# An audio tower on one core: token weights mixed right behind their load, and the work of the opening put into another order

## The chip, the cores and the metric

The kernel runs on one core of one Trainium2 chip. Each of the core's engines works through its own queue in order: TensorE (PE in the profile; PEld are its weight loads), VectorE (DVE), ScalarE (ACT), GpSimd (POOL) and SyncE (SP, which issues most DMAs). They wait for each other on semaphores that the kernel sets by hand. The metric is the device time in microseconds of the whole kernel.

## The reference

Sixteen sequences of 375 x 256 go through one layer. All of it is computed in float32.

```python
# x (16, 375, 256); three shifted copies side by side, then a linear map
x = jnp.concatenate([input[:, o:o + t_out] for o in (0, 3, 6)], axis=-1)
h = jnp.einsum('btd,od->bto', x, W) + b                          # 369 tokens
# gated recurrence on the normalised h
gi = jnp.einsum('ntc,hc->nth', layernorm(h), Wi)
gate, u = jnp.split(gi, 2, axis=-1)                               # 384 each
u = causal_depthwise_conv4(u) + conv_b
fg = jnp.einsum('nth,gh->ntg', u, Wg) + bg
forget, inp = jnp.split(fg, 2, axis=-1)
alpha = jnp.exp(-8.0 * softplus(forget_base) * sigmoid(forget))
beta = jnp.sqrt(1.0 - alpha ** 2 + 1e-06)
state = scan(lambda s, a, x: a * s + x, alpha, beta * sigmoid(inp) * u)
h = h + jnp.einsum('nth,ch->ntc', gelu(gate) * state, Wo)
# feed-forward with weights reduced to their sign times a mean magnitude
g = gelu(jnp.einsum('bsd,hd->bsh', layernorm(h), alpha1 * sign(w1)) + b1)   # 1024
out = h + jnp.einsum('bsh,dh->bsd', g, alpha2 * sign(w2)) + b2
```

## The kernel before

Products in float32 are made of a high and a low part (float32r): each operand is rounded by a copy on ScalarE (`_h`), the rest is formed by a subtraction on VectorE or POOL (`_l`), and TensorE adds three products (two where one side is a sign). `split_product` (L1225) issues them all, so in the profile nearly every matmul has this line, and the tile names tell them apart. A sequence has 369 tokens: three tiles of 123, or 369 columns.

TensorE's stages for sequence n, by the names of the code: A(n) the token map, transposes of the normalised h, B(n) the map to gate and u, C_forget(n) and C_input(n) the forget and input gates, D(n) the output map of the recurrence, transposes of the second norm, E(n) and F(n) the two feed-forward maps. The body of the loop over i (`body`, 16 times on each engine) works on several sequences at once: TensorE does C(i), A(i+1), E(i-1), B(i+1), D(i), F(i-1). The first two bodies (i = 0 and 1) are written out by hand and differ from the others. Sequences 0, 1 and 2 use the token weights as they are. From sequence 3 (`DIRECT`) on the token map is made of five products in place of nine: x is turned into five differences (`x_differences`, `x_differences_late` on POOL, `x_combine` on VectorE), and the weights into five mixtures `gw_h`, `gw_l`. The outer two mixtures are scaled copies (`outer_weights`), the inner three come from `mix_weights` on VectorE (five instructions into `tok_sum`, `tok_mix` and `tok_r1`), are rounded by `inner_weights` on ScalarE and get their low parts from `mixed_low` on VectorE.

In the kernel before, the raw token weights are loaded into the staging area of the first feed-forward weights (`stage_a`, part of `sums`), which w1T then overwrites; SyncE therefore waits for the token weights' high and low parts before it issues w1T and woT. The mixing comes late, in body 1: POOL adds high and low parts together again (`tok_sums`, L413), and VectorE mixes behind `u_low` of body 1 (L888 to L897), followed by `mixed_low` (L904) and `add_att(1)` (L1030).

Each engine's order in the opening, before the change:

- VectorE: splits of the token weights (`lo_part`, L821), `add_tok(0)` (L836, L839), `moments` (L914 to L924), `wg_low(0)` (L1047), `norm` (xn, L932), then the convolution (`conv_by_chunk`, L953), `u_low` (L973), `input_term` (L978), `scale_input` (L991), `recur` (L998), `gated` (L1006), `y_low` (L1012). For sequences 0 and 1, `gated`, `y_part` and `y_low` each take all three chunks of 128 channels at once; from sequence 2 on they take two and one.
- POOL: `split_x(0)`, `split_x(1)` (L383), wi_l (L496), `rsqrt` (L419), `wg_low(1)`, `wg_low(2)`, `rsqrt`, `fold_w1` (L484), `fold_w2` (L476, waits for `input_term(0)`), `split_x(2)`, then in body 1 `residual(0, 0)` (L436), `rsqrt`, `tok_sums`, `rsqrt` of sequence 2, the five differences of x(3) (L392 to L400).
- ScalarE: high parts of x and the weights (`hi_part`, L523), signs (L528), magnitudes (L534), `last_tap` (L590), `u_parts` (L606), `gate_gelu` (L598), `gates_tanh` (L617), `xa_parts` (L581), `decays` (table load L630, exponentials L633, square, logarithm and exponential for beta, L644 to L651), `y_part` (L683).
- TensorE: `busy` (warming products), A(0), A(1) tiles 0 and 1, transposes (L1297), A(1) tile 2, B(0); body 0: C_forget(0), transposes, C_input(0) and B(1) in turns; body 1: C_forget(1), C_input(1), the sums for alpha1 and alpha2 (L1536, L1539), A(2) tile 0, D(0), A(2) tiles 1 and 2, transposes of sequence 0's second norm, E(0) with the transposes of sequence 2 inside, B(2), D(1), F(0).

`add_att(0)`, the second norm of sequence 0 and `xb_low(0)` lie between D(0) and E(0) on VectorE; E(0) is the first feed-forward product.

## Time and profile before

| | |
|---|---|
| median of 3 runs | 608.65 us (608.42 to 608.80) |
| the profiled execution | 608.72 us |
| its span | 606.9 us |
| TensorE (PE) busy | 581.8 us, 96% |
| VectorE (DVE) busy | 524.4 us, 86% |
| ScalarE (ACT) busy | 443.2 us, 73% |
| POOL busy | 203.8 us, 34% |

The profile is of one execution; its own time is 0.07 us from the median, and 1.8 us of it lie outside the span. A busy share is an average over the whole span: what a stage is worth is read from the stage, by the time that an engine stood idle there and by what ended the wait.

### The profile page before, as it was taken

What the parts mean: (1) busy time and instruction counts of PE and PEld (TensorE: products, weight loads), DVE (VectorE), ACT (ScalarE), POOL (GpSimd) and SP (SyncE); (2) the same over time, 40 slices, a digit from 0 to 9 for tenths busy, and PEclk for the clock granted to TensorE, in tenths of its full rate; (3) what the DMA queues carried; (4) which work ended last, traced back from release to release, by engine and by line L of the source; (5) the groups of instructions that cost most, each with busy time, mean ns of one, the idle gap of its engine ahead of it and who ended that gap; (6) DMA issues with size and microseconds to landing.
All of it is one profiled execution on the core that took longest, in us unless ns stands there. A gap on an engine that the chain in (4) does not pass through costs nothing.

```text
span 606.9 us, 10462 instructions
## 1 busy us (share of the span) xinstructions
PE 581.8 (96%) x3976; PEld 575.5 (95%) x3976; DVE 524.4 (86%) x1132; ACT 443.2 (73%) x659; POOL 203.8 (34%) x200
## 2 busy tenths in 40 slices
PE   8999699799999999999999999999999999999895
PEld 8989689799999999999999999999999999999785
DVE  4876889898898989899898989999898989978764
ACT  4687665785959687795959688695959778694842
POOL 4414442507043351606143251605234250401140
PEclk9999979899999999999999999999999999999989
DMA  8400000100101010000101010010101000000001
GB/s 320 147 1 27 0 1 1 31 20 2 52 1 50 1 41 12 21 30 3 50 2 52 1 37 14 4 49 1 51 2 50 3 14 14 5 22 1 27 1 50
DMA packets 5918, 18.38 MB, mean 30 GB/s; under 512 B 582, under 2 KB 951, under 8 KB 5484
## 3 DMA queue, kind: packets, MB, share of 16 engines
q1 hardware_dynamic: 5580, 17.43, 8.6%
q8 instruction: 31, 0.51, 0.3%
q10 hardware_dynamic: 288, 0.28, 0.2%
q14 instruction: 19, 0.16, 0.1%
HBM read 11.67 MB, written 6.05 MB: 29 GB/s over the span
## 4 chain that ended last, share of the span: by engine, by line
PE 69%; DVE 11%; issue 10%; ACT 6%; POOL 2%; DMA 1%; SPq 0%; ACTq 0%; DVEq 0%; POOLq 0%
PE ps L1225 66%; PE ps L1297 3%; DVE uc L953 2%; DVE xn L932 1%; DMA sums<-wtokT 1%; DVE state L998 1%; POOL rstd L419 1%; ACT g_h L668 1%; DVE state L1006 1%; ACT decay L633 1%; DVE state L991 1%; POOL v_l L405 1%; DVE g_l L1023 1%; ACT state L617 0%; DVE state L978 0%
## 5 line engine op out<-in xcount | busy, mean ns | idle before, releaser
L405 POOL TENSOR_TENSOR v_l<-v,v_h 128x1230 fp32r<-128x1230 f32 x13 | 44.4, 3416 | 213.1 <-ACT v_h L548 213.1
L1225 PE MATMUL ps<-u_h,wg_h 128*128 128x370 f32 x288 | 97.9, 340 | 1.1 <-DVE u_l L973 1.1
L1225 PE MATMUL ps<-u_l,wg_h 128*128 128x370 f32 x288 | 96.0, 333 | 0.0
L1225 PE MATMUL ps<-u_h,wg_l 128*128 128x370 f32 x288 | 95.8, 333 | 0.0
L1225 PE MATMUL ps<-xb_h,w_sign 128*128 128x370 f32 x256 | 87.8, 343 | 2.3 <-DVE xb_l L984 2.2
L1225 PE MATMUL ps<-w_sign,g_l 128*123 128x256 f32 x384 | 89.3, 281 | 0.0
L1225 PE MATMUL ps<-w_sign,g_h 128*123 128x256 f32 x384 | 89.1, 281 | 0.0
L1225 PE MATMUL ps<-xb_l,w_sign 128*128 128x370 f32 x256 | 86.3, 337 | 0.0
L953 DVE SCALAR_TENSOR_TENSOR uc<-ps,par,uc 128x368 f32<-128x368 f32 (+2 forms) x144 | 77.0, 593 | 2.0 <-ACT uc L590 1.6
L659 ACT ACTIVATE g<-ps,par,alpha 128x369 f32<-128x369 f32 x128 | 75.2, 695 | 2.3 <-PE ps L1225 2.2
L1225 PEld LDWEIGHTS ps<-w_sign,g_l 128*123 128x123 f32 x384 | 69.2, 184 | 0.0
L1225 PEld LDWEIGHTS ps<-w_sign,g_h 128*123 128x123 f32 x384 | 69.2, 184 | 0.0
L1225 PE MATMUL ps<-xa_h,wi_h 128*128 128x370 f32 x192 | 63.9, 333 | 0.7 <-DVE xa_l L938 0.7
L1225 PE MATMUL ps<-xa_h,wi_l 128*128 128x370 f32 x192 | 63.8, 332 | 0.0
L1225 PE MATMUL ps<-xa_l,wi_h 128*128 128x370 f32 x192 | 63.4, 330 | 0.0
L617 ACT ACTIVATE decay<-ps,half_bg 128x369 f32<-128x369 f32 x48 | 26.7, 570 | 49.6 <-PE ps L1225 49.6
L1023 DVE TENSOR_TENSOR g_l<-g,g_h 128x738 fp32r<-128x738 f32 (+1 forms) x36 | 54.7, 1522 | 3.9 <-ACT g_h L668 3.7
L606 ACT ACTIVATE u_h<-uc 128x369 fp32r<-128x369 f32 x48 | 23.2, 513 | 47.5 <-DVE uc L953 47.4
L419 POOL TENSOR_TENSOR rstd<-var_eps,mhalf 123x3 f32<-123x3 f32 (+2 forms) x33 | 29.1, 883 | 81.8 <-DVE var_eps L924 81.8
L1225 PEld LDWEIGHTS ps<-u_h,wg_h 128*128 128x128 f32 x288 | 54.6, 190 | 1.6 <-issue 1.0
L1225 PEld LDWEIGHTS ps<-u_l,wg_h 128*128 128x128 f32 x288 | 54.8, 190 | 0.0
L1225 PEld LDWEIGHTS ps<-u_h,wg_l 128*128 128x128 f32 x288 | 54.7, 190 | 0.0
(174 smaller groups left out, 1639.5 us busy)
## 6 DMA issues: line engine op xcount, KB each, us to landing
x_raw<-xT SPq DMA_DIRECT2D x16, 375.0 KB, 8.9
out<-sums SPq DMA_DIRECT2D x15, 369.0 KB
g<-wgT SPq DMA_DIRECT2D x1, 1152.0 KB, 10.7
sums<-w1T SPq DMA_DIRECT2D x1, 1024.0 KB, 6.2
g<-w2T SPq DMA_DIRECT2D x1, 1024.0 KB, 4.8
sums<-wtokT SPq DMA_DIRECT2D x2, 384.0 KB, 6.4
uc<-wiT SPq DMA_DIRECT2D x1, 768.0 KB, 8.5
beta<-woT SPq DMA_DIRECT2D x1, 384.0 KB, 7.6
```

The costliest lines, as they stand in the source:

```text
L405: pool.tensor_tensor(v_l[:, :, :, :].rearrange("p j k t -> p (j k t)"), v[:, :, :, :].rearrange("p j k t -> p (j k t)"), raw(v_h[:, :, :, ...
L419: pool.tensor_tensor(rstd[which][0:TT, tiles], var_eps[which][0:TT, tiles], mhalf[0:TT, tiles], ALU.pow).then_inc(rstd_ready[which], 1)
L606: act.activation(u_h[:, c, 0:T], uc[:, n % 2, c], ACT.Copy).then_inc(u_hi, 1)
L617: act.activation(dst, ps[:, fg_banks(n)[m], 0:T], ACT.Tanh, scale=0.5, bias=half_bg[:, m:m + 1]).then_inc(tanh_ready, 1)
L633: act.activation(decay[:, n % 2, c], decay[:, n % 2, c], ACT.Exp, scale=decay_c[:, c:c + 1], bias=decay_c[:, c:c + 1]).then_inc(decay_read ...
L659: act.activation(g[:, c], ps[:, e_banks(n)[c], 0:T], ACT.Gelu, scale=alpha1[:, c:c + 1], bias=par[:, S_B1 + c:S_B1 + c + 1]).then_inc(g_re ...
L668: act.activation(g_h[:, a:b], g[:, a:b], ACT.Copy).then_inc(g_hi, 1)
L932: dve.tensor_scalar(xn[0:TT, t], h[0:TT, n % NH, t], mean[which][0:TT, t:t + 1], rstd[which][0:TT, t:t + 1], ALU.subtract, ALU.mult).then_ ...
L953: dve.scalar_tensor_tensor(out=uc[:, n % 2, c, d:T], in0=ps[:, BANK_U[c], 0:T - d], scalar=par[:, w:w + 1], in1=uc[:, n % 2, c, d:T], op0= ...
L1023: dve.tensor_tensor(g_l[:, a:b], g[:, a:b], raw(g_h[:, a:b]), ALU.subtract).then_inc(g_lo, 1)
L1225: ins = pe.matmul(acc, a, b, start=(first and k == 0), stop=(last and k == len(pairs) - 1))
L1297: ins = pe.transpose(ps[:, banks[c], t * TT:(t + 1) * TT], xn[0:TT, t, c * P:(c + 1) * P], ident[0:TT, 0:TT])
```

## The change

The raw token weights are loaded into `decay`, whose first use is later than the mixing, so that they outlive their split. Five mixing instructions follow: four directly behind the two splits on VectorE (`mix_weights`), the fifth (`mix_differences`) behind `wg_low(0)`; the results go to the second half of `gate` and to `decay`. `tok_sums` is gone. ScalarE rounds the first two mixtures between wi_h and wg_h, the third behind the signs of w1; VectorE forms their low parts behind `softplus_end` and behind `input_term(0)`. SyncE no longer waits before w1T and woT.

Moved besides: POOL does `split_x(2)` and the differences of x(3) directly behind the folds, `fold_w2` no longer waits for `input_term(0)`, `rsqrt` comes ahead of `residual(0, 0)`, and that waits for ffn_low's first part. ScalarE does wo_h and the signs of w2 between the `u_parts` of sequence 0, the magnitudes of w2 and `last_tap(1)` ahead of `x_part(2, 0)`, the last `u_parts` of sequence 1 inside `decays(0)`, and all of `gate_gelu(1)` behind it. VectorE does `x_combine(3, 1)` ahead of `scale_input(0)`, and `gated`, `y_part` and `y_low` take two chunks and one for every sequence.

```diff
 Y_TERMS = (4, 3, 1, 0, 2)
+INNER = ((4, -0.5), (1, 1.0 / 6), (3, -1.0 / 6))
 LN_EPS = 1e-5
...
 stage_o = flat_beta[:, 0:KH * DIM]
-tok_r = flat_sums[:, NT * DIM:3 * NT * DIM]
-tok_r0, tok_r1, tok_r2 = (tok_r[:, k * KX * DIM:(k + 1) * KX * DIM] for k in range(NT))
-tok_sum, tok_mix = flat_beta[:, 0:KX * DIM], flat_beta[:, KX * DIM:2 * KX * DIM]
+flat_decay, flat_gate = (a[:, :, :, :].rearrange("p s a b -> p (s a b)") for a in (decay, gate))
+tok_r0, tok_r1, tok_r2, tok_dif = (flat_decay[:, k * KX * DIM:(k + 1) * KX * DIM] for k in range(NT + 1))
+tok_sum, tok_mix = (flat_gate[:, a:a + KX * DIM] for a in (KH * T, KH * T + KX * DIM))
 g = sb("g", [P, KF, T])
...
 flat_uh, flat_ul = (a[:, :, :].rearrange("p a b -> p (a b)")[:, 0:KH * T] for a in (u_h, u_l))
-tok_raw = stage_a[:, 0:NJ * DIM].rearrange("p (j o) -> p j o", j=NJ)
+tok_raw = flat_decay[:, 0:NJ * DIM].rearrange("p (j o) -> p j o", j=NJ)
...
 x_diff, x_terms = sem("x_diff"), sem("x_terms")
-tok_whole, tok_mixed, gw_hi, gw_lo = sem("tok_whole"), sem("tok_mixed"), sem("gw_hi"), sem("gw_lo")
+tok_mixed, gw_hi, gw_lo = sem("tok_mixed"), sem("gw_hi"), sem("gw_lo")
 tok_done, h_ready = sem("tok_done"), sem("h_ready")
...
 def y_before(n):
...
-    return n if n <= 2 else 2 * n - 2
...
-def y_groups(n):
...
-    return ((0, KH),) if n < 2 else ((0, 2), (2, KH))
+    return 2 * n
...
+y_groups = ((0, 2), (2, KH))
...
 def gated_parts(n):
...
         cols = slice(k * NJ // 2 * DIM, (k + 1) * NJ // 2 * DIM)
-        sp_eng.dma_start(stage_a[:, cols], wtokT[:, cols]).then_inc(in_tok[k], 16)
+        sp_eng.dma_start(flat_decay[:, cols], wtokT[:, cols]).then_inc(in_tok[k], 16)
     load(1, 1)
...
-    sp_eng.wait_ge(w_hi, 2)
-    sp_eng.wait_ge(w_lo, 2)
     sp_eng.dma_start(stage_a, w1T).then_inc(in_w1, 16)
...
-    def tok_sums():
...
-        pool.wait_ge(alpha_sum, 2)
-        pool.tensor_tensor(tok_r, raw(flat_gh[:, 0:NJ * DIM]), raw(flat_gl[:, 0:NJ * DIM]),
-                           ALU.add).then_inc(tok_whole, 1)
...
     def rsqrt(n, which, tiles=slice(0, NT)):
...
     def residual(n, p):
...
         if at(n, 0):
-            pool.wait_ge(h2_ready, NT)
+            pool.wait_ge(g_lo, 1)
         else:
...
                 x_differences_late(n + 3, 1 - p)
-        if at(n, 1):
-            pool.wait_ge(gw_lo, 3)
         if not at(n, 0) and not at(n, 1):
...
         ins.then_inc(outb_ready, 1)
-        if at(n, 0):
-            rsqrt(0, 1)
...
     def body(i, p):
         if at(i, 1):
-            residual(0, 0)
-            tok_sums()
-        if at(i, 1):
+            rsqrt(0, 1)
             rsqrt(2, 0, slice(0, 2))
             rsqrt(2, 0, slice(2, NT))
+            residual(0, 0)
         elif exists(i + 1) and not at(i, 0):
             rsqrt(i + 1, 0)
-        if at(i, 0):
-            split_x(2, p)
-        if at(i, 1):
-            x_differences(3, 1)
-            x_differences_late(3, 1)
         if not at(i, 0) and exists(i + 2):
...
         pool.wait_ge(abs_ready, 2)
-        pool.wait_ge(v_ready, 1)
         for k in range(3):
...
     fold_w2()
+    split_x(2, 0)
+    x_differences(3, 1)
+    x_differences_late(3, 1)
     pool.wait_ge(in_row, 16)
...
-    def inner_weights():
...
-        for k, (j, src, scale) in enumerate(((4, tok_sum, -0.5), (3, tok_r1, -1.0 / 6), (1, tok_mix, 1.0 / 6))):
-            act.wait_ge(tok_mixed, (3, 5, 5)[k])
+    def inner_weights(ks):
...
+        for k in ks:
+            j, scale = INNER[k]
+            src = (tok_sum, tok_mix, tok_dif)[k]
+            act.wait_ge(tok_mixed, 3 + k)
             act.activation(gw_h[:, j].rearrange("p k d -> p (k d)"), src, ACT.Copy,
...
     hi_part(wi_h[:, :, :].rearrange("p a b -> p (a b)"), stage_i, in_wi)
+    inner_weights((0, 1))
     hi_part(wg_h[:, :, :].rearrange("p a b -> p (a b)"), stage_c, in_wg)
     signs(w1_sign, stage_a, in_w1)
+    inner_weights((2,))
...
     def xa_parts(n, banks):
...
     def decays(n):
...
         act.preload_act_table_set("natural_log_exp_and_others")
+        if at(n, 0):
+            u_parts(1, [2])
         for c in range(KH):
...
                 act.wait_ge(w_lo, 3)
-            if at(n, 2):
-                act.wait_ge(gw_lo, 3)
             act.activation(beta[:, :, :], decay[:, n % 2], ACT.Square).then_inc(sq_ready, 1)
...
         need(act, ffn_done, n)
-        if at(n, 0) and half == 0:
-            act.wait_ge(tok_whole, 1)
         act.activation(g_h[:, a:b], g[:, a:b],
...
     def y_part(n):
-        for k, (a, b) in enumerate(y_groups(n)):
+        for k, (a, b) in enumerate(y_groups):
             act.wait_ge(y_ready, y_before(n) + k + 1)
...
     last_tap(0)
-    u_parts(0)
+    u_parts(0, [0])
+    hi_part(wo_h[:, :, :].rearrange("p a b -> p (a b)"), stage_o, in_wo)
+    u_parts(0, [1])
+    signs(w2_sign, stage_b, in_w2)
+    u_parts(0, [2])
     gate_gelu(0, 0)
-    signs(w2_sign, stage_b, in_w2)
-    hi_part(wo_h[:, :, :].rearrange("p a b -> p (a b)"), stage_o, in_wo)
...
     def first(i, p):
...
+        act.wait_ge(tok_mixed, 5)
         gates_tanh(0, range(KH))
...
         gates_tanh(0, [KH])
+        magnitudes(2, stage_b)
+        last_tap(1)
         x_part(2, 0)
-        last_tap(1)
-        magnitudes(2, stage_b)
         gates_tanh(0, [KH + 1])
...
         gates_tanh(0, [KH + 2])
-        u_parts(1, [1, 2])
-        gate_gelu(1, 1, GATE_ORDER[:1])
+        u_parts(1, [1])
         act.wait_ge(sp_step, SP_STEPS)
         decays(0)
-        gate_gelu(1, 1, GATE_ORDER[1:])
+        act.wait_ge(gw_lo, 3)
+        gate_gelu(1, 1)
         gates_tanh(1, range(KH))
...
         u_parts(i + 1)
-        if at(i, 1):
-            inner_weights()
...
     def mix_weights():
...
-        dve.wait_ge(tok_whole, 1)
-        dve.wait_ge(xt_ready, 2)
         dve.tensor_tensor(tok_sum, tok_r0, tok_r2, ALU.add).then_inc(tok_mixed, 1)
...
                                  op0=ALU.mult, op1=ALU.add).then_inc(tok_mixed, 1)
...
+    def mix_differences():
...
         dve.wait_ge(tok_mixed, 3)
-        dve.scalar_tensor_tensor(out=tok_r1, in0=tok_r1, scalar=-2.0, in1=tok_sum,
+        dve.scalar_tensor_tensor(out=tok_dif, in0=tok_r1, scalar=-2.0, in1=tok_sum,
                                  op0=ALU.mult, op1=ALU.add).then_inc(tok_mixed, 1)
...
-    def mixed_low():
...
-        for k, (j, src, scale) in enumerate(((4, tok_sum, -0.5), (3, tok_r1, -1.0 / 6), (1, tok_mix, 1.0 / 6))):
-            dve.wait_ge(gw_hi, 4 + k + 1)
+    def mixed_low(ks):
...
+        for k in ks:
+            j, scale = INNER[k]
+            src = (tok_sum, tok_mix, tok_dif)[k]
+            dve.wait_ge(gw_hi, k + 1)
             dve.scalar_tensor_tensor(out=gw_l[:, j].rearrange("p k d -> p (k d)"), in0=src, scalar=scale,
...
     def gated(n, p, k=0):
-        a, b = y_groups(n)[k]
+        a, b = y_groups[k]
         dve.wait_ge(scanned, 3 * n + b)
...
     def y_low(n, k=0):
-        a, b = y_groups(n)[k]
+        a, b = y_groups[k]
         dve.wait_ge(y_hi, y_before(n) + k + 1)
...
+    mix_weights()
     dve.wait_ge(in_row, 16)
...
     wg_low(0)
+    mix_differences()
     norm(0, 0, 0, xn, xn1_ready, t1_done)
...
     softplus_end()
+    mixed_low((0, 1))
     xa_low(1, BANK_T1_SECOND)
...
         input_term(0)
+        mixed_low((2,))
+        x_combine(3, 1)
         scale_input(0)
-        recur(0)
-        gated(0, 0)
-        y_low(0)
+        recur(0, range(0, 2))
+        gated(0, 0, 0)
+        recur(0, range(2, KH))
+        gated(0, 0, 1)
+        y_low(0, 0)
+        y_low(0, 1)
...
             xa_low(i + 1, BANK_T1)
-            recur(i, range(1, KH))
-            gated(i, p)
-            x_combine(3, 1)
-            y_low(i)
+            recur(i, range(1, 2))
+            gated(i, p, 0)
+            recur(i, range(2, KH))
+            gated(i, p, 1)
+            y_low(i, 0)
+            y_low(i, 1)
         else:
...
         u_low(i + 1)
-        if at(i, 1):
-            mix_weights()
-            mixed_low()
         add_att(i, p)
...
     def A_terms(n):
...
         if n == DIRECT:
+            pe.wait_ge(gw_hi, 7)
             pe.wait_ge(gw_lo, 3)
...
                     pe.wait_ge(y_lo, y_before(n) + 1 + k)
-                elif t == 0 and k in [a for a, b in y_groups(n)]:
+                elif t == 0 and k in [a for a, b in y_groups]:
                     pe.wait_ge(y_lo, y_before(n) + 1 + (k > 0))
```

## Rows read from the trace of the kernel before

**Rows 1.** The table by stretch: start:end, length, each engine's busy time, clock, DMA

```profile
60.00:125.00 65.00, 55.24 (x352) 53.57 (x352) 57.08 (x122) 45.03 (x66) 24.91 (x24) 0.90 0.04 11
77.90:82.70 4.80, 4.76 (x16) 4.79 (x16) 4.61 (x12) 3.35 (x5) 3.73 (x5) 0.50 0.01 3
101.50:114.50 13.00, 9.60 (x65) 9.12 (x64) 11.79 (x31) 7.44 (x11) 4.93 (x8) 0.97 0.01 2
114.50:120.30 5.80, 5.80 (x29) 5.80 (x28) 5.35 (x19) 5.40 (x7) 3.91 (x4) 0.78 0.24 70
199.00:570.00 371.00, 369.83 (x2567) 368.58 (x2566) 335.35 (x732) 283.57 (x427) 125.27 (x120) 1.00 0.07 21
```

**Rows 2.** TensorE's timeline: start, duration, line, instruction, [idle before <- what ended it]

```profile
63.60 0.35 PE L1225 MATMUL ps<-wo_h,g_h 128*123 128x256 f32 x1 [0.83 <-DVE g_l L1012]
...
75.37 1.12 PE L1297 MATMUL ps<-ident,xn 123*128 123x123 f32 x6 [4.08 <-DVE xn L932]
77.94 0.65 PE L1225 MATMUL ps<-xb_h,w_sign 128*128 128x370 f32 x1 [1.45 <-DVE xb_l L984]
...
113.47 1.39 PE L1297 MATMUL ps<-ident,xn 123*128 123x123 f32 x6 [2.38 <-DVE sums L1041]
```

**Rows 3.** The chain of waits in order of time: start, duration, what

```profile
102.18 0.60 DVE beta L888
...
107.18 0.99 DVE h L1030 x3
```

**Rows 4.** VectorE's timeline, columns as in rows 2

```profile
8.35 1.84 DVE L821 TENSOR_TENSOR g_l<-sums,g_h 128x768 fp32r<-128x768 f32 x2 [0.30 <-ACT g_h L523]
13.00 0.42 DVE L836 TENSOR_TENSOR h<-ps,row 123x256 f32<-123x256 f32 x1 [2.81 <-PE ps L1225]
...
15.99 0.36 DVE L914 TENSOR_TENSOR moment<-stats 123x6 f32<-123x6 f32 x1
...
18.58 1.06 DVE L932 TENSOR_SCALAR xn<-h,mean,rstd 123x256 f32<-123x256 f32 x3 [0.75 <-POOL rstd L419]
...
54.46 2.31 DVE L991 TENSOR_TENSOR state<-state,beta 128x1107 f32<-128x1107 f32 x1 [5.49 <-ACT beta L651]
...
71.71 4.15 DVE L932 TENSOR_SCALAR xn<-h,mean,rstd 123x256 f32<-123x256 f32 x3 [0.17 <-POOL rstd L419]
...
82.82 1.24 DVE L998 TENSOR_TENSOR_SCAN state<-decay,state 128x369 f32<-128x369 f32 x1
...
89.46 0.67 DVE L876 SCALAR_TENSOR_TENSOR v<-v 128x492 f32<-128x492 f32 x1
...
90.48 0.42 DVE L881 SCALAR_TENSOR_TENSOR v<-x_raw,v 128x246 f32<-128x246 f32 x1
```

**Rows 5.** POOL's timeline, the same columns

```profile
10.22 1.52 POOL L383 TENSOR_TENSOR g_l<-x_raw,g_h 128x750 fp32r<-128x750 f32 x1 [3.37 <-ACT g_h L542]
12.77 3.55 POOL L496 TENSOR_TENSOR wi_l<-uc,wi_h 128x1536 fp32r<-128x1536 f32 x1 [1.03 <-ACT wi_h L523]
...
49.11 4.60 POOL L476 TENSOR_TENSOR g<-g 128x1024 f32<-128x1024 f32 x3 [13.88 <-DVE state L978]
53.79 1.81 POOL L383 TENSOR_TENSOR v_l<-x_raw,v_h 128x750 fp32r<-128x750 f32 x1
68.23 2.15 POOL L436 TENSOR_TENSOR sums<-h,row 123x256 f32<-123x256 f32 x3 [12.63 <-DVE h L1030]
...
71.65 3.42 POOL L413 TENSOR_TENSOR sums<-g_h,g_l 128x1536 f32<-128x1536 f32 x1
...
79.61 0.71 POOL L392 TENSOR_TENSOR v<-x_raw 128x246 f32<-128x246 f32 x1
...
83.24 1.24 POOL L400 TENSOR_TENSOR v<-x_raw 128x246 f32<-128x246 f32 x1
```

**Rows 6.** ScalarE's timeline, the same columns

```profile
41.26 1.91 ACT L534 ACTIVATE g<-g 128x2048 f32<-128x2048 f32 x1
...
54.38 1.28 ACT L598 ACT_TABLE_LOAD   x1
```

## What I expect, and why

> **What bounds the kernel now.** I read the table by stretch first. From 199 to 570 us TensorE is busy for 369.8 of 371 us at the full clock, so those sequences cost what their matmuls cost. In 60 to 125 us it is busy for 55.2 of 65 at a mean clock of 0.90 [rows 1]. Whatever the change saves must come from this opening, and TensorE's timeline there shows where it stands still: 0.83 us before the first attention product D(0) at 63.60, 4.08 before the transposes at 75.37, 1.45 before the first feed-forward product E(0) at 77.94, 2.38 before the transposes at 113.47 [rows 2]. After the long stops the clock is at its lower level: 0.50 (1.2 GHz) in 77.9 to 82.7, 0.78 on average in 114.5 to 120.3 [rows 1].
>
> The chain of waits says why the last stop is there. From 102.18 to 107.18 it is on VectorE, in the mixing of the token weights and their low parts; add_att(1), which the transposes need, queues behind that [rows 3]. The stop at 75.37 is a stop on a shared port: VectorE's xn takes 4.15 us for three instructions (1.06 elsewhere), and its first ends no earlier than POOL's tok_sums, 71.65 + 3.42 = 75.07 [rows 4, 5]. The same is seen at 54.46, where scale_input(0) takes 2.31 and waits for split_x(2) on POOL until 55.60, and at 15.99, where a tiny moment lasts until wi_l ends at 16.32 (12.77 + 3.55). add_tok at 13.00, with one operand in PSUM, runs beside wi_l untouched [rows 4, 5]. So VectorE instructions with two SBUF operands (and xn) and POOL's exclude each other for a whole instruction. Where both have work queued they take turns: a difference on POOL needs 0.71 at 79.61, but 1.24 at 83.24, where it waits for the scan that VectorE began at 82.82, and the scan needs 1.24 since it waited for the difference before [rows 4, 5].
>
> All times below are on the clock of the old trace.
>
> **The head: mixing right behind the load.** mix_weights is four instructions of 0.60 [rows 3]. They stand on VectorE behind the two splits that end at 8.35 + 1.84 = 10.19, and add_tok(0) starts at 13.00 after 2.81 idle [rows 4]; 2.4 us would just fit. But every one has two SBUF operands, and POOL has split_x(1) from 10.22 and wi_l from 12.77 [rows 5]. Taking turns: the first mix until 10.8, split_x(1) (1.52) until 12.3, the second mix until 12.9, wi_l (3.55) until 16.4, the third and the fourth until 17.6. If POOL wins the first turn, the fourth ends at 17.7. add_tok(0), its statistics, rstd and xn are queued behind them. First add to xn is 18.58 - 13.00 = 5.6 now; 0.9 of it goes (waits for tiles that are then long ready, and for the port), and 0.6 comes with mix_differences ahead of xn: xn starts at 22.9, 4.3 late. TensorE then stands from 19.3 to 23.3, much like the 4.08 us of rows 2, and the 18 matmuls of A(1) that follow run partly at the lower clock: 0 to 1.9 us more, 0.6 taken, as convolution and activation cover the rest. Everything after hangs on xa and the first convolution: **head +4.9** (bounds: +0.6 where the port does not bind and only mix_differences counts, +6.2 with the clock low throughout; no gain, since work is only added here). On ScalarE inner_weights((0, 1)) wait for mixes 3 and 4 and hold wg_h and w1's signs behind them to about 22; xa_parts(0) is not ready before 24, so that is covered. The removed waits on SyncE let w1T and woT queue earlier, behind wgT on the same queue; ScalarE idles before it needs either: nothing.
>
> **First decays and y of sequence 0.** magnitudes(2) moves ahead of last_tap(1), from 41.26 [rows 6] to about 37.1. fold_w2, freed of its wait for input_term, starts at 39.0, and POOL runs fold_w2 (4.60), split_x(2) (1.81) and five differences (0.71 each) [rows 5] until about 49.5 alone, 52.2 in turns with the three u splits, input_term(0) and mixed_low((2,)). The conv beside them reads PSUM and is not held. Here the change adds a wait: x_combine(3, 1) waits for all five differences and scale_input(0) is queued behind it. 52.2 + 1.4 (three instructions from 89.46 to 90.90 [rows 4]) is 53.6, about when beta is ready: now 54.38 (the table load behind it starts then [rows 6]), less the gelu chunk that moves behind, but with u_parts(1, [2]) ahead of the exponentials. scale_input(0) so starts 0.9 earlier and takes 1.2 instead of 2.31 (less the 1.14 from 54.46 to 55.60), as POOL has run dry. Splitting gated and y_low in two lets ScalarE round the first part while VectorE scans the third chunk: y_lo stands at 60.4 instead of 63.5. gate_gelu(1) moves behind the decays; C_input(1)'s last group needs its first chunk at 54.6, and it comes at 54.0: covered by 0.6, one for one beyond that.
>
> D(0) can start at 60.4 to 61.9 (A(2)'s first tile ahead of it at either clock), attention is added from 64.0 on, and the norm then has no POOL work against it: residual(0, 0) (2.15, its turns stretch the moments at 69.2) and tok_sums (3.42) are gone from 68.23 to 75.07 [rows 5]. rstd comes at 67.8, xn until 69.2, the transposes without a stop, xb_low at 70.7, E(0) at 71.3 instead of 77.94: **-6.6**.
>
> **The clock of E(0).** Its first 16 matmuls take 4.8 us at 0.50 [rows 1], 2.4 at the full clock. The stop before them shrinks from 4.08 + 1.45 with transposes between to about 1.7; that lies between the 0.83 that left the clock up and the 2.38 that brought it down [rows 1, 2]. I take half, **-1.2** (0 to -2.4). The Trainium skill ("TensorE: Matmul & The Clock Gate", Part 1) says that the point at which the clock changes is not tied to the kernel and varies from run to run; by that one kernel could fall on either side, 1.2 us from the forecast. The three runs of before lie within 0.38 us, so this trace's stops show no such flip.
>
> **The end of body(1).** With the five mixes and three low parts gone, add_att(1) follows u_low directly. TensorE's idle time in 101.5 to 114.5 is 13.00 - 9.60 = 3.4, the lower clock costs 0.22 x 5.8 = 1.3 behind it [rows 1] and 0.5 in the transposes. VectorE's path is then 5.0 shorter, so TensorE's own work sets the end: 5.2. residual(0, 0) and v_l now meet ffn_low and u_low on the port, 0.4 back: **-4.8** (0.5 either way).
>
> Sum: +4.9 - 6.6 - 1.2 - 4.8 = -7.7 from the profiled execution's 608.72 us (span 606.9 and 1.8 around it; the median is 608.65): **601.0 us**. Steady sequences and tail are unchanged. The bounds of head and clock make it 599.1 to 603.5.
>
> **Rivals.** VectorE first: its queued mixes keep the port until all four are done, the fourth ends at 14.0, wi_l runs until 17.6 and holds the moments that long, xn starts at 20.6: head +2.0, **598.1**. Against it stand the turns at 82 to 84 [rows 4, 5]. The Trainium skill ("SBUF — State Buffer", Who interferes with whom) lets whichever instruction issues first have the port pair for its whole length; read so that a queued instruction counts as issued, it favours this case; the turns speak for the forecast.
> Port not binding: mixes in the idle 2.81, head +0.6, **596.7**. Against it: three places of rows 4.
> POOL holds on: fold_w2, split_x(2) and differences run through from 39.0 before VectorE's u splits get in; POOL is done at 39.0 + 9.9 = 48.9, and only then come the u split of chunk 0, the last conv, the decays and beta, 3.7 later than forecast; E(0) gains 2.9 and no clock: 601.0 + 3.7 + 1.2 = **605.9**, more if TensorE also stops for gate_gelu(1). Against it again the turns.
> Slower: x_combine(3, 1) ahead of scale_input(0). If POOL's chain starts where it does now, at 49.11 (ScalarE late with magnitudes(2) or x_part(2, 0)), it ends at 49.11 + 4.60 + 1.81 + 4.87 (the five in turns, 79.61 to 84.48) = 60.4; scale_input(0) at 61.8, E(0) at 79.5, 1.5 late and cold: 608.7 + 4.9 + 1.5 - 4.8 = **610.3**. It decides from the fifth difference at about 60 on. The earlier magnitudes(2) speaks against it.
>
> **How the numbers follow.** Forecast 0.58, VectorE first 0.13, port not binding 0.08, POOL holds on 0.17, slower 0.04. About 0.2% (1.2 us) is what a measurement here tells from no change. Faster takes all but the last and the top of POOL's case: 0.92; same 0.04; slower 0.04. The range 596.5 to 605.5 leaves out half of port not binding, half of POOL holds on, and slower.
>
> **What would show it.** Head: the third and fourth mix behind wi_l's end near 16.4, first add near 17.6, xn near 22.9, TensorE idle some 4 us before the first transposes; mixes done by 13 would make the head step wrong. y: POOL done with the fifth difference near 52 + 4.9, scale_input(0) at 1.2 us, xn of sequence 0 at about 1.06, no 4 us stop before its transposes. E(0)'s granted clock decides the third term. No stop over 1 us before the transposes in body(2), or the fourth is wrong. A stop in C_input(1) before its last group, or before the alpha products, would mean that gate_gelu(1) became the wait.

## The result, and the profile after

The changed kernel takes **598.51 us** (median of 4 runs, 597.22 to 599.98) beside 608.72 for the kernel before; the ratio is 0.9827, interval 0.9811 to 0.9842. It is faster by 10.2 us. The forecast was 601.0, 2.5 us more, with a range of 596.5 to 605.5.

The profiled execution of the changed kernel took 599.98 us (span 598.2), 8.74 less than that of before. Its table by stretch (start:end, length, busy time and instructions of each engine, TensorE's granted clock, the share of the DMA engines, GB/s) answers to [rows 1]:

```profile
core 0: us, PE busy (x) PEld busy (x) DVE busy (x) ACT busy (x) POOL busy (x), PEclk, DMA share, GB/s
20.00:24.00 4.00, 1.51 (x8) 1.54 (x9) 3.78 (x11) 2.38 (x3) 2.44 (x2) 0.70 0.00 0
24.00:28.00 4.00, 4.00 (x20) 4.00 (x20) 1.58 (x5) 3.89 (x4) 2.77 (x4) 0.50 0.20 31
60.00:125.00 65.00, 62.94 (x445) 62.33 (x444) 57.70 (x130) 54.00 (x84) 16.79 (x18) 1.00 0.04 13
72.00:90.00 18.00, 16.46 (x112) 16.14 (x111) 14.92 (x39) 16.53 (x26) 2.22 (x3) 1.00 0.00 1
```

TensorE is busy for 62.9 of the 65 us from 60 to 125 where it was 55.2, at full clock where it was 0.90. The loss is now at the front: 20 to 28 us, at 0.70 and 0.50.

TensorE's timeline (start, duration, engine, line, operation, tiles, shapes, count, and in brackets the idle time before it with what ended it) answers to [rows 2]:

```profile
22.49 1.47 PE L1294 MATMUL ps<-ident,xn 123*128 123x123 f32 x6 [3.35 <-DVE xn L921]
...
60.69 0.44 PE L1221 MATMUL ps<-u_h,wg_h 128*128 128x370 f32 x1 [0.52 <-ACT gate L585]
...
66.67 0.28 PE L1221 MATMUL ps<-wo_h,g_h 128*123 128x256 f32 x1
...
74.14 0.80 PE L1294 MATMUL ps<-ident,xn 123*128 123x123 f32 x6
76.47 0.41 PE L1221 MATMUL ps<-xb_h,w_sign 128*128 128x370 f32 x1 [1.54 <-DVE xb_l L973]
...
80.63 0.79 PE L1294 MATMUL ps<-ident,xn 123*128 123x123 f32 x6
...
105.81 0.79 PE L1294 MATMUL ps<-ident,xn 123*128 123x123 f32 x6
...
113.75 0.79 PE L1294 MATMUL ps<-ident,xn 123*128 123x123 f32 x6
```

Below, T(0) and T(1) are the transposes at 74.14 and 105.81, which stood at 75.37 and 113.47 [rows 2]. The next ones after each, here at 80.63 and 113.75, stood in the kernel before at

```profile
84.31 0.79 PE L1297 MATMUL ps<-ident,xn 123*128 123x123 f32 x6
...
123.05 0.79 PE L1297 MATMUL ps<-ident,xn 123*128 123x123 f32 x6
```

The stops of 4.08 and 2.38 before the transposes are gone. New are 3.35 before the first transposes and 0.52 at 60.69, where C_input(1)'s last group waits for ScalarE's gate_gelu(1). From 60.69 on TensorE runs without a pause through D(0) at 66.67.

VectorE's timeline, for [rows 4]. L872 to L878 are the four mixes, L884 is mix_differences:

```profile
9.96 0.68 DVE L872 TENSOR_TENSOR gate<-decay 128x512 f32<-128x512 f32 x1
10.56 2.00 DVE L873 SCALAR_TENSOR_TENSOR gate<-decay 128x512 f32<-128x512 f32 x1
12.49 0.68 DVE L876 TENSOR_TENSOR gate<-gate,decay 128x512 f32<-128x512 f32 x1
13.09 4.04 DVE L878 SCALAR_TENSOR_TENSOR gate<-decay,gate 128x512 f32<-128x512 f32 x1
17.05 0.41 DVE L822 TENSOR_TENSOR h<-ps,row 123x256 f32<-123x256 f32 x1
...
21.09 0.69 DVE L884 SCALAR_TENSOR_TENSOR decay<-decay,gate 128x512 f32<-128x512 f32 x1
21.93 1.06 DVE L921 TENSOR_SCALAR xn<-h,mean,rstd 123x256 f32<-123x256 f32 x3
...
29.88 2.38 DVE L942 SCALAR_TENSOR_TENSOR uc<-ps,par,uc 128x368 f32<-128x368 f32 x4 [0.34 <-ACT uc L577]
...
57.53 0.42 DVE L867 SCALAR_TENSOR_TENSOR v<-x_raw,v 128x246 f32<-128x246 f32 x1
58.95 1.31 DVE L980 TENSOR_TENSOR state<-state,beta 128x1107 f32<-128x1107 f32 x1 [1.00 <-ACT beta L638]
...
73.34 1.06 DVE L921 TENSOR_SCALAR xn<-h,mean,rstd 123x256 f32<-123x256 f32 x3 [0.24 <-POOL rstd L410]
```

and POOL's, for [rows 5] (L380 is split_x, L476 wi_l, L456 fold_w2, L397 the fifth difference):

```profile
10.08 1.93 POOL L380 TENSOR_TENSOR g_l<-x_raw,g_h 128x750 fp32r<-128x750 f32 x1 [3.18 <-ACT g_h L525]
12.62 3.96 POOL L476 TENSOR_TENSOR wi_l<-uc,wi_h 128x1536 fp32r<-128x1536 f32 x1 [0.60 <-ACT wi_h L506]
...
44.23 4.61 POOL L456 TENSOR_TENSOR g<-g 128x1024 f32<-128x1024 f32 x3 [3.92 <-ACT g L517]
...
53.89 0.93 POOL L397 TENSOR_TENSOR v<-x_raw 128x246 f32<-128x246 f32 x1
```

The second mix runs only behind split_x(1), which ends at 12.01. The fourth, 4.04 us for an instruction that takes 0.68 elsewhere, runs only behind wi_l, which ends at 16.58 and had itself waited for the third. At 73.34 xn takes 1.06 for three instructions, where it took 4.15 beside tok_sums.

### The profile page after: what moved, and what is told of

Read it like the earlier page. It is cut to its first block, busy times and chain, and to the rows that moved or that the text cites. A ratio compares the mean times of both kernels' runs of the same rounds, so it can differ in the third digit from the quotient of the medians.

```text
span 598.2 us, 10468 instructions
## 1 busy us (share of the span) xinstructions
PE 577.7 (97%) x3976; PEld 572.9 (96%) x3976; DVE 523.8 (88%) x1136; ACT 443.5 (74%) x661; POOL 200.9 (34%) x199
## 4 chain that ended last, share of the span: by engine, by line
PE 72%; issue 11%; DVE 7%; ACT 4%; POOL 3%; DMA 1%; SPq 0%; POOLq 0%; ACTq 0%; DVEq 0%
PE ps L1221 69%; PE ps L1294 3%; DMA uc<-wiT 1%; POOL rstd L410 1%; DVE uc L942 1%; DVE xn L921 1%; DVE state L987 1%; POOL wi_l L476 1%; ACT decay L622 1%; POOL v_l L402 1%; DVE state L995 0%; ACT state L604 0%; DVE state L980 0%; ACT g_h L653 0%; DVE state L967 0%
## 5 line engine op out<-in xcount | busy, mean ns | idle before, releaser
L1221 PE MATMUL ps<-xb_h,w_sign 128*128 128x370 f32 x256 | 86.3, 337 | 2.4 <-DVE xb_l L973 2.3
L1221 PE MATMUL ps<-xb_l,w_sign 128*128 128x370 f32 x256 | 84.8, 331 | 0.0
```

The lines of the kernel that those rows point to most:

```text
L1221: ins = pe.matmul(acc, a, b, start=(first and k == 0), stop=(last and k == len(pairs) - 1))
```

## The experiments

All ratios are against the kernel before, run on the same chip. r1 to r4 ran together, so did r5 to r8, and r9 to r11.

**r1_after: the changed kernel once more.**

> The changed kernel once more, beside the others on one chip. Theory (port plus clock in the head): the profile again shows the fourth mix waiting for wi_l until about 16.6, xn of sequence 0 at 21.9, TensorE standing 3 us before the first transposes and the clock at its lower level for some us between 20 and 28; time 597 to 600. If the clock's fall in the head is not tied to the kernel, profiles of it fall apart there by up to 1.7 us and the times scatter by as much, as the four times so far do (597.2 to 600.0). Rival (scatter has another cause): the head looks the same in both profiles and the scatter shows elsewhere.

Measured: 598.68 us (597.45 to 599.84), ratio 0.9836 (0.9820 to 0.9853). The same stretches of its profile, to be held against the first table; the last had clock 0.89 in the profile above:

```profile
20.00:24.00 4.00, 1.46 (x8) 1.43 (x9) 3.78 (x12) 2.50 (x3) 2.39 (x2) 0.83 0.00 0
24.00:28.00 4.00, 4.00 (x25) 4.00 (x25) 2.33 (x6) 3.82 (x4) 2.81 (x4) 0.74 0.18 31
560.00:570.00 10.00, 7.89 (x62) 7.29 (x61) 8.55 (x17) 8.59 (x14) 0.00 (x0) 1.00 0.01 4
```

The first transposes start at 22.54 with 3.34 idle, as above, but the clock is back sooner: the first convolution is at 28.81 instead of 29.88, and T(1) 1.06 earlier. At 566.06 against 567.11 the lead is still 1.05, and by the transposes at 573.88 against 576.38 it is 2.50. So the two executions, 597.45 and 599.98, differ by the clock in two places, with the same stops ahead of it. Of 2.5 us of scatter, one part lies in the head and 1.45 near the end.

**r2_warm_head: products that keep TensorE busy while it waits for xn.**

```diff
             A(1, (0, 1))
+            busy(BANK_T1_FIRST[0], 16)
             pe.wait_ge(ident_ready, 1)
```

> The changed kernel with 16 warming products put into the stall between A(1)'s second tile and the first transposes (about 2.6 us of TensorE time where it stands 3.1). Theory: the head's 5.1 us are 3.35 of port (xn at 21.9 instead of 18.6) and 1.7 of low clock in A(1)'s third tile and B(0); with the products the clock stays at 2.4 GHz, the first convolution starts at 28.2 instead of 29.9 and the whole is 1.0 to 2.0 us faster than the changed kernel, with less scatter. Rival (the 1.7 us are VectorE's moments of sequence 1 or ScalarE's magnitudes of w1, not the clock): no change within 0.3 us.

Measured: 597.52 us (596.49 to 598.80), ratio 0.9812 (0.9794 to 0.9830), 1.2 under r1. The clock is 1.00 from 20 to 28. From xn (22.43) to the first convolution (28.63) it is then 6.20 us, as in the kernel before (18.58 to 24.78); it was 6.83 in r1 and 7.95 in the profile above. So the lower clock in the head costs 0.6 to 1.75 us. xn itself came 0.45 later than in r1, since POOL had the first turn here (below). The ranges of the two kernels' times overlap, so the clock's price rests on the profiles and not on the 1.2 us.

**r3_pool_waits and r9_pool_waits_again: POOL held until the four mixes are done.**

```diff
             split_x(0, 0)
+            pool.wait_ge(tok_mixed, 4)
             split_x(1, 1)
```

> The changed kernel with one wait more: POOL starts split_x(1) only when the four mixes are done. Theory (port): the mixes run back to back from 10.0 to 12.4, add_tok(0) starts at 13.0 as before the change; split_x(1) runs 12.4 to 14.0, wi_l to 17.6, which holds the moments from 16.0 to 17.6 and mix_differences comes on top: xn at 20.6 instead of 21.9, TensorE's stall 1.8 instead of 3.1, and if that leaves the clock up the first convolution starts 2 to 3 us earlier: 2 to 3 us faster than the changed kernel. Rival (the mixes are slow by themselves, two operands from SBUF beside the load's DMAs): the mixes still take until 16 to 17 and nothing is gained, rather 1 us lost through the late wi_l.

> The change with POOL held until the four mixes are done, once more, as the reference for the two kernels beside it: 594.6 us as before (594.2 to 596.5), mixes of 0.68 each back to back, no stop of more than 1.3 us before the first transposes, full clock from 20 to 28 us. If its earlier lead of 4 us over the changed kernel was one of scatter, it comes out at 597 or more.

Measured: r3 594.63 us (594.20 to 596.48), ratio 0.9769 (0.9751 to 0.9788); r9 595.10 (594.72 to 596.27), ratio 0.9775 (0.9758 to 0.9793). VectorE in r3:

```profile
10.30 0.68 DVE L873 TENSOR_TENSOR gate<-decay 128x512 f32<-128x512 f32 x1
10.90 0.69 DVE L874 SCALAR_TENSOR_TENSOR gate<-decay 128x512 f32<-128x512 f32 x1
11.50 0.68 DVE L877 TENSOR_TENSOR gate<-gate,decay 128x512 f32<-128x512 f32 x1
12.11 0.68 DVE L879 SCALAR_TENSOR_TENSOR gate<-decay,gate 128x512 f32<-128x512 f32 x1
...
20.16 1.06 DVE L922 TENSOR_SCALAR xn<-h,mean,rstd 123x256 f32<-123x256 f32 x3
...
26.36 1.88 DVE L943 SCALAR_TENSOR_TENSOR uc<-ps,par,uc 128x368 f32<-128x368 f32 x3 [0.76 <-ACT uc L578]
```

The same four mixes take 0.68 each and end before the first add would come. wi_l moves to 14.34 and runs its 3.55 there, beside work with one operand in PSUM, and rsqrt follows. xn is at 20.16 against 21.98 in r1, the convolution at 26.36 against 28.81. That 2.45 is kept: T(1) is at 102.32 against 104.75, and the two profiled executions, both at full clock from 560 to 570, are 2.44 apart (595.01 and 597.45). The medians are 4.05 apart, as the other three runs of r1 have a mean granted clock of 0.989 to 0.992, those of r3 one of 0.994 to 0.998. In the profiles of r3 and r9 the clock is 1.00 from 20 to 28; where the other executions of r1 lost theirs no profile shows.

**r4_before_head_mixes: four instructions of the mixes' shape in the kernel before.** Their results are not used; nothing else is changed.

```diff
+            dve.tensor_tensor(flat_decay[:, 0:512], th[0], th[2], ALU.add)
+            dve.scalar_tensor_tensor(out=flat_decay[:, 512:1024], in0=th[1], scalar=2.0, in1=th[0],
+                                     op0=ALU.mult, op1=ALU.add)
+            dve.tensor_tensor(flat_decay[:, 1024:1536], th[0], th[1], ALU.add)
+            dve.scalar_tensor_tensor(out=flat_decay[:, 1536:2048], in0=th[2], scalar=4.0, in1=th[1],
+                                     op0=ALU.mult, op1=ALU.add)
             dve.wait_ge(in_row, 16)
             add_tok(0, 0)
```

> The kernel before with four more instructions on VectorE behind the two splits of the token weights, of the shape of the four mixes (two operands of 512 in SBUF), into unused space; nothing else is changed and their results go nowhere. Theory (port): as in the changed kernel the second waits for split_x(1) and the fourth for wi_l, add_tok(0) starts at 17.0 instead of 13.0, xn at 21.2 (no mix_differences here), and the kernel is 4 to 5 us slower than before, 1.0 to 1.7 of it by the clock. Rival (there is room for 2.4 us in VectorE's 2.81 us of idle time): no change within 0.5 us.

Measured: 613.67 us (613.12 to 614.37), ratio 1.0077 (1.0062 to 1.0092), 4.7 over its kernel before.

```profile
11.07 2.00 DVE L1053 SCALAR_TENSOR_TENSOR decay<-g_h 128x512 f32<-128x512 f32 x1
...
13.60 4.04 DVE L1056 SCALAR_TENSOR_TENSOR decay<-g_h 128x512 f32<-128x512 f32 x1
...
29.02 2.38 DVE L953 SCALAR_TENSOR_TENSOR uc<-ps,par,uc 128x368 f32<-128x368 f32 x4
```

The last of these lines stands in the kernel before at

```profile
24.78 3.65 DVE L953 SCALAR_TENSOR_TENSOR uc<-ps,par,uc 128x368 f32<-128x368 f32 x6 [0.77 <-ACT uc L590]
```

The same pattern, 2.00 and 4.04, with no data of the mixing in it. The head's loss is the place of four two-operand instructions, and it reaches the end of the kernel nearly whole: 4.2 at the convolution, 4.7 at the end.

**r5_before_pool_order: only the port stop at 75.37 taken out of the kernel before.** POOL forms the three reciprocal roots first, then `residual(0, 0)` and `tok_sums`.

```diff
-                if at(n, 0):
-                    rsqrt(0, 1)
...
                 if at(i, 1):
+                    rsqrt(0, 1)
+                    rsqrt(2, 0, slice(0, 2))
+                    rsqrt(2, 0, slice(2, NT))
                     residual(0, 0)
                     tok_sums()
-                if at(i, 1):
-                    rsqrt(2, 0, slice(0, 2))
-                    rsqrt(2, 0, slice(2, NT))
```

> The kernel before with POOL's order in body 1 changed alone: rsqrt of sequence 0's second norm and both rsqrt of sequence 2 come first, residual(0, 0) and tok_sums behind them. Theory (the 4.08 us stop before the transposes of sequence 0's second norm is the port): xn there takes 1.06 instead of 4.15, the moments are not stretched, the transposes start at 71.5 instead of 75.4, E(0) starts 3.5 to 4.5 us earlier and near the full clock; 3 to 6 us faster than before, less what tok_sums now takes from norm(2), scale_input(1) and recur(1). Rival (the wait only moves): tok_sums holds sequence 2's norm or sequence 1's recurrence for its 3.4 us, and E(0)'s second half or B(2) stops instead; within 1.5 us of before.

Measured: 607.57 us (10 runs, 606.07 to 608.41), ratio 0.9976 (0.9963 to 0.9988): 0.9 us.

```profile
72.39 0.80 PE L1295 MATMUL ps<-ident,xn 123*128 123x123 f32 x6
74.66 0.41 PE L1223 MATMUL ps<-xb_h,w_sign 128*128 128x370 f32 x1 [1.48 <-DVE xb_l L982]
...
84.17 0.68 PE L1223 MATMUL ps<-xa_h,wi_h 128*128 128x370 f32 x1 [3.21 <-DVE xa_l L936]
...
112.49 0.85 PE L1295 MATMUL ps<-ident,xn 123*128 123x123 f32 x6 [2.42 <-DVE sums L1039]
```

The stop of 4.08 is gone and E(0) starts 3.28 earlier, at full clock. Then tok_sums meets the first scan of sequence 1 (VectorE, then POOL):

```profile
79.62 4.07 DVE L996 TENSOR_TENSOR_SCAN state<-decay,state 128x369 f32<-128x369 f32 x1
79.15 3.75 POOL L413 TENSOR_TENSOR sums<-g_h,g_l 128x1536 f32<-128x1536 f32 x1
```

xa_low(2) is queued behind that scan, so B(2) stops for 3.21 at 84.17; T(1) comes 0.98 earlier, with the old stop before it. A port stop that is only moved is paid a little later. The change gains at 75.37 since tok_sums is gone altogether; the mixing is paid for in the head.

**r10_fold_waits: the rival that ends slower, priced.** r9, but fold_w2 waits for input_term(0) as it did before.

```diff
                 pool.wait_ge(abs_ready, 2)
+                pool.wait_ge(v_ready, 1)
                 for k in range(3):
```

> As r9, but fold_w2 on POOL waits for input_term(0) again, as in the kernel before, while x_combine(3, 1) stays ahead of scale_input(0) as in the changed kernel. This prices the rival that x_combine's wait makes the kernel slower. Theory: POOL's chain starts at 52.5 (end of input_term(0) in r3) instead of 40.7; fold_w2 4.6, split_x(2) 1.8, five differences alone 3.6 end near 62.5, x_combine near 64, so scale_input(0) comes at 64 instead of 55.45, and VectorE shows some 8 us of waiting for POOL. TensorE stops before D(0) for 7 to 8 us, the clock falls behind it: 8 to 11 us slower than r9, so some 603 to 605. Rival: the wait costs only what x_combine is moved, since body 1 has room later: 0 to 3 us.

Measured: 603.66 us (602.45 to 604.79), ratio 0.9913 (0.9893 to 0.9933), 8.6 over r9. VectorE, then TensorE:

```profile
61.21 0.67 DVE L864 SCALAR_TENSOR_TENSOR v<-v 128x492 f32<-128x492 f32 x1 [9.71 <-POOL v L397]
```

```profile
69.01 0.55 PE L1223 MATMUL ps<-wo_h,g_h 128*123 128x256 f32 x1 [6.55 <-DVE g_l L1003]
...
81.23 0.41 PE L1223 MATMUL ps<-xb_h,w_sign 128*128 128x370 f32 x1 [1.54 <-DVE xb_l L975]
```

x_combine waits 9.71 us for the fifth difference with scale_input(0) queued behind it, TensorE stops 6.55 before D(0), and E(0) is 8.49 later than in r9 (72.74). With POOL's chain early, as in the change, the same wait is not there at all: at 58.95 of the first profile VectorE waits 1.00 for beta. x_combine's place is safe only because fold_w2 was freed.

**r8_y_whole: gated, y_part and y_low of sequences 0 and 1 in one piece again**, on top of r3.

```diff
-                recur(0, range(0, 2))
-                gated(0, 0, 0)
-                recur(0, range(2, KH))
-                gated(0, 0, 1)
-                y_low(0, 0)
-                y_low(0, 1)
+                recur(0)
+                gated(0, 0)
+                y_low(0)
...
```

> The kernel of r3_pool_waits with one part of the change undone: gated, y_part and y_low take all three chunks at once for sequences 0 and 1, as before the change. Theory: y_lo of sequence 0 comes 1.1 us later (65.8 to 66.9 in the changed kernel's profile), and the tanh, input_term, add_att and xn behind it with it: 0.8 to 1.3 us slower than r3_pool_waits. Rival (TensorE's A(2) tile hides it): no change within 0.3 us.

Measured: 597.66 us (595.94 to 598.15), ratio 0.9806 (0.9785 to 0.9826), 2.6 over r9. In its profile D(0) starts at 63.64 behind a stop of 0.34 (62.95 without one in r9), T(0) is at 71.60 (70.41) and T(1) at 103.93 (102.10). r9 is 0.19 ahead at the first transposes already; beside r3, which starts alike (20.72 against 20.70), T(1) is 1.61 later. So the split is worth 1.6 us at T(1), above the 0.8 to 1.3 expected; the rest of the timed difference lies within the scatter.

**r6_tail_back: eight additions of 512 columns back on VectorE behind u_low(2)**, on top of r3, with square(2) on ScalarE waiting for them. They stand for the mixes and low parts that the change takes from there.

```diff
                 u_low(i + 1)
+                if at(i, 1):
+                    for k in range(8):
...
+                        dve.tensor_tensor(flat_beta[:, 0:512], flat_beta[:, 0:512], flat_beta[:, 512:1024],
+                                          ALU.add).then_inc(tail_ready, 1)
                 add_att(i, p)
```

> The kernel of r3_pool_waits (594.6 us) with eight adds of 512 behind u_low(2) on VectorE, where the kernel before mixed; their results go nowhere. Theory: 4.9 us on VectorE's path to add_att(1), of which TensorE's transposes in body 2 have 1.3 in hand: TensorE stops about 3.6 us, and its clock falls behind that for another 1.0 to 1.8: 4.5 to 5.5 us slower than r3_pool_waits. Rival (VectorE has more room there than the trace shows): under 2 us.

Measured: 602.24 us (600.43 to 602.63), ratio 0.9880 (0.9859 to 0.9901), 7.6 over r3.

```profile
106.76 1.49 PE L1303 MATMUL ps<-ident,xn 123*128 123x123 f32 x6 [4.42 <-DVE sums L1033]
...
117.26 0.79 PE L1303 MATMUL ps<-ident,xn 123*128 123x123 f32 x6
```

```profile
90.00:125.00 35.00, 30.58 (x190) 30.29 (x189) 31.48 (x71) 22.11 (x33) 12.31 (x13) 0.90 0.08 23
```

That is more than the 4.5 to 5.5 expected. The eight additions take 5.76 us, not 4.9 (the mixes and low parts took 5.0 in the kernel before), and give a stop of 4.42 on TensorE, so some 1.3 us were to spare, as assumed. The clock falls behind the stop: from T(1) to the next transposes it is 10.50 us here and 7.94 in r3, 2.6 more. This is the larger part of the miss: 1.0 to 1.8 was expected for the clock. Stop and clock make 7.0.

**r7_port_free_head: more taken off the head's path.** r3 and, besides, wi_l in two halves around rsqrt and xn, wg_low(0) and mix_differences behind the norms, fold_w1 behind xa_low(1), w2's signs behind gate_gelu(0), and on ScalarE the third of inner_weights behind gates_tanh.

```diff
             pool.wait_ge(tok_mixed, 4)
             split_x(1, 1)
...
+            wi_low(0)
             rsqrt(0, 0)
             pool.wait_ge(xn1_ready, NT)
+            wi_low(1)
...
-            wg_low(0)
-            mix_differences()
             norm(0, 0, 0, xn, xn1_ready, t1_done)
```

> The changed kernel with the head put in an order that keeps the port free: POOL starts split_x(1) when the four mixes are done, forms wi_l in two halves with the first rstd between them and the second half behind xn; wg_low(0) and mix_differences move off the path to xn; fold_w1 waits until xa_low of sequence 1 is done, the signs of w2 move behind gate_gelu(0). Theory: xn of sequence 0 starts near 18.0 (18.6 in the kernel before, 21.9 in the changed one, 20.2 in r3_pool_waits), TensorE has no stop over 0.5 us before the first transposes, softplus_end takes 1 us instead of 3.1, B(1) starts 0.8 earlier; 2 to 3.5 us faster than r3_pool_waits, 591 to 593. Rival (r3's rest of 1.2 us stop is covered by ScalarE's chain of table load and magnitudes ahead of last_tap): no more than 1 us faster than r3_pool_waits.

Measured: 596.05 us (593.92 to 596.27), ratio 0.9776 (0.9755 to 0.9798): no gain over r3, where 2 to 3.5 us were expected. The first transposes come at 19.18 instead of 20.72, but later (VectorE, then TensorE):

```profile
53.77 0.67 DVE L868 SCALAR_TENSOR_TENSOR v<-v 128x492 f32<-128x492 f32 x1 [1.10 <-POOL v L397]
...
70.01 0.98 PE L1300 MATMUL ps<-ident,xn 123*128 123x123 f32 x6 [0.73 <-DVE xn L927]
72.58 0.65 PE L1227 MATMUL ps<-xb_h,w_sign 128*128 128x370 f32 x1 [1.58 <-DVE xb_l L979]
...
78.00 0.79 PE L1300 MATMUL ps<-ident,xn 123*128 123x123 f32 x6
```

beta is ready at 53.65, 1.70 before r3's 55.35. But fold_w1's new place puts POOL's chain back: its fifth difference ends at 53.73 (51.33 in r3), x_combine waits for it, and scale_input(0) starts at 55.13, only 0.32 before r3. So of the lead of 1.54 there are 0.60 left at T(0), behind a new stop of 0.73, and E(0)'s first part is at low clock: 5.42 us to the next transposes, against 4.16 in r9 (there no stop before T(0), and 1.53 before E(0)). Three of its runs have a mean granted clock of 0.991 or 0.992 and take 595.9 to 596.3; the fourth has 0.998 and takes 593.92. So the head's gain was lost in two places, 0.9 in POOL's queue and 1.25 on the clock. The rival's time came, but not its cause: ScalarE's chain was early here.

**r11_xa_before_mixed_low: the low parts of x(1) first.** r9 with two lines exchanged on VectorE.

```diff
-            mixed_low((0, 1))
             xa_low(1, BANK_T1_SECOND)
+            mixed_low((0, 1))
```

> As r9, but on VectorE the low parts of the normalised x(1) go ahead of the two low parts of the mixed weights that the change put before them (1.29 us). TensorE's stop of 1.11 us before B(1) at 39.35 should shrink to about 0.2, as xa_h ends at 37.48 on ScalarE. If TensorE's own products set when sequence 0's decays are ready, 0.5 to 0.9 us faster than r9; if ScalarE's queue does (magnitudes until 40.65, then last_tap), within 0.3 us of r9.

Measured: 594.90 us (594.30 to 595.30), ratio 0.9769 (0.9752 to 0.9785), 0.2 under r9: the same. In the profiles it leads by 1.78 at D(0) (61.17 against 62.95), by 1.33 at T(0), where TensorE now waits 0.30 for xn, and by 1.08 at T(1); stops of 1.11 and 0.52 are gone. The medians don't show that 1.1 us. The two executions of r9 at a mean clock of 0.994 and 0.995 took 596.11 and 596.27, and all four of r11, at 0.994 to 0.995, took 594.30 to 595.30; r9's three shorter ones had 0.997 to 0.998. That agrees with a lead at like clock but doesn't prove it, as 0.6 of the 1.8 between the two profiled executions is the last store; whether this order itself costs some of the clock stays open too. By the medians it is level with r3 and r9, and all three beat both kernels.

## Why the prediction was right, and where it was off

Every term can be read off between markers of the two profiles, [rows 1, 2, 4] and those above.

| term | forecast | measured | from |
|---|---|---|---|
| head | +4.9 | +5.1 | first convolution 24.78, now 29.88 |
| of it, xn late | +4.3 | +3.35 | 18.58, now 21.93 |
| of it, clock behind | +0.6 | +1.75 | the rest |
| first decays, y, up to E(0) | -6.6 | -6.6 | 77.94 to 76.47 is -1.47; less the head |
| clock of E(0) | -1.2 | -2.2 | E(0) to the next transposes: 6.37, now 4.16 |
| end of body(1) | -4.8 | -5.6 | from there to the second next (113.75): 38.74, now 33.12 |
| last store | 0 | +0.7 | from the end of its issue to the end of the span: 5.6, now 6.2 |
| sum | -7.7 | -8.6 | 608.72, now 599.98: -8.74 |

The forecast case came: the two engines take turns, so the mixes wait for POOL, and the sequence-0 path and body 1 give back more than that. That the sum lands so near is in part luck: in the head two errors of about 1 us cancel, and the 1.8 us by which the last two gains were put too small are partly taken back by the last store. That 0.7 is no price of the change: r4 and r5, made from the kernel before, take 6.1 and 6.2 from the last issue to the end, and r11 takes 5.6. The median lies another 1.5 us under the profiled execution, which was the slowest of the four; r1 shows where executions part. The inner band of 599.1 to 603.5 missed that median; nor does it follow from the bounds given, as a head of +0.6 and a clock of -2.4 make 595.5. What ScalarE's new order and the earlier w1T and woT are worth by themselves, no run shows.

**The head.** The mechanism is shown by r3 and r4, one taking the wait away and one adding nothing but it. One step of the working failed: "the third and the fourth until 17.6". Only the fourth waited for wi_l. The step forgot that wi_l itself waits for ScalarE's wi_h, until 12.62; the third mix was queued at 12.49 and went first, by 0.13 us. So the first add came at 17.05 instead of 17.6; the other 0.4 by which xn was early lies between the two, 4.88 us where 5.3 was taken. POOL does not always lose the first turn: in r2 VectorE's second split waited for ScalarE until 9.57, split_x(1) began at 10.36 ahead of the first mix (2.00), and xn was at 22.43. The clock term was too small in turn, 1.75 where 0.6 was taken out of 0 to 1.9, and the two errors nearly cancel. "VectorE first" (+2.0) is what r3 makes by force, with wi_l following undisturbed and rsqrt at 18.62: its first convolution is 1.58 later than in the kernel before.

**Sequence 0.** POOL's chain started at 44.23, 39.1 on the old clock (forecast 39.0), and its last difference ended at 54.82, 49.7 on the old clock, not 52.2: the five took 3.96 us where 3.55 is their sum at 0.71, so the turns cost 0.4 and not 2.7. x_combine was done at 57.95, and VectorE then waited 1.00 for beta, so the added wait cost nothing. y's low part was ready at 65.77, 60.7 on the old clock (60.4). But it did not set D(0). The step "covered by 0.6" failed: gate_gelu(1) starts at 60.16 on ScalarE, behind a table load of 1.28,

```profile
60.16 1.22 ACT L585 ACTIVATE gate<-ps 128x369 f32<-128x369 f32 x3
```

and TensorE waits 0.52 for it, then runs through to D(0) at 66.67, 0.9 after y was ready. That is inside the interval given for D(0) (60.4 to 61.9, here 61.6), so E(0) came out right. r8 shows that y in one piece would have been the later of the two.

**The clock of E(0)** was put at half of 2.4; the full clock held in this profile (72 to 90 at 1.00) and in every other profile of the change and its variants but r7. The full 2.2 was thus the better guess, and half of it a coin's toss. The prediction's sentence that "this trace's stops show no such flip" did not carry over. The Trainium skill ("TensorE: Matmul & The Clock Gate", Part 1) has the point of change vary from run to run of one kernel. r1 beside the first profile agrees: one kernel, stops of 3.34 and 3.35, and 0.74 against 0.50 in the same four microseconds, 1.06 us apart at T(1).

**The end of body(1)** was mis-sized by 0.8: the 0.4 held back for residual(0, 0) and v_l did not come, since TensorE never stopped, and the low clock behind T(1) cost 1.64 (9.58 from T(1) to the next transposes, now 7.94) where 1.8 was taken. The stops of 1.02 and 2.38 are 3.4, as taken; the other 0.6 lies in pieces before T(1), and no run shows its cause. The stop and its clock are what r6 brings back (4.42 and 2.6).

## What to carry to other kernels

Before moving VectorE work with two SBUF operands into an idle stretch, lay POOL's queue beside it and ask when each of POOL's instructions has its own inputs: here one 0.68 us instruction took 4.04, and one wait on POOL, which had time, was worth more (2.4 us at the same clock, 3.4 to 4.1 by the medians) than either finer reordering, r7 or r11. A stop that is taken from one place while its cause stays in a queue comes back at the next wait: in r5 all but 0.9 of the 4.1 us came back. And a wait in front of a queue is safe or ruinous by what feeds it: freeing fold_w2 is what makes x_combine's new place cost nothing instead of 8.6 us.

## What the runs showed of the hardware

Two queued VectorE instructions can pass between two of POOL's when POOL's next one lacks its input for 0.13 us; which engine gets the first turn differed between two kernels that are the same up to there, by which was ready first (split_x(1) at 10.08 taking 1.93 behind the first mix of 9.96, or at 10.36 taking 1.54 ahead of that of 10.44). The Trainium skill ("SBUF — State Buffer", Who interferes with whom) calls the shared port pair an exclusive lock and has issue order decide who blocks; the rows agree, as a mix of 0.68 takes 2.00 behind split_x (1.54 by itself) and 4.04 behind wi_l (3.55 by itself).

E(0) began behind a stop of 1.48 to 1.59 us, with no stop above 0.73 before the transposes ahead of it, in eleven profiles (the changed kernel, r1 to r3, r5 to r11). In ten the 4.2 us up to the next transposes show the full clock; in r7 they are 5.42, and there the 0.73 stood before the transposes. r8 and r11 had 0.25 and 0.30 in that place and kept the clock; in r4, with 4.10 there and 1.51 before E(0), they are 6.42.
